# Two statistics stages in one kernel: sums moved to TensorE, results on 128 partitions, first loads of the next stage issued earlier

**Profile.** One profiled execution on the slowest core, in us unless ns is written; L12 is line 12 of the kernel. 1 busy time (PEld: TensorE's weight loads), 2 busy tenths in 40 slices (PEclk: granted clock), 3 DMA queues, 4 the chain that ended last, 5 costly groups with the idle time before them and its releaser, 6 DMA issues. The chain is left out here.

```text
span 13562.5 us, 232173 instructions
## 1 busy us (share of the span) xinstructions
PE 13066.3 (96%) x75776; PEld 10992.0 (81%) x75776; DVE 11161.1 (82%) x14321; ACT 8262.7 (61%) x10990; POOL 4974.3 (37%) x4380
## 2 busy tenths in 40 slices
PE   6999989999998999999999999879999999999999
PEld 5999967777776777777777777579999999999999
DVE  5666657777776888888888888789999999999999
ACT  4777744444443777777777777645555555555555
POOL 1111122222222666666666666423333333333332
PEclk9999999999999999999999999989999999999999
DMA  5999888888887555555555555444444444444443
GB/s 158 258 258 255 246 271 284 276 283 278 281 289 233 131 140 138 140 138 140 139 140 140 141 141 141 113 129 116 126 128 127 114 128 128 128 114 128 128 127 88
DMA packets 1788986, 2327.31 MB, mean 172 GB/s; under 512 B 43521, under 2 KB 1544897, under 8 KB 1739073
## 3 DMA queue, kind: packets, MB, share of 16 engines
q1 hardware_dynamic: 1702658, 1839.83, 45.1%
q0 software_dynamic: 86016, 484.84, 16.2%
HBM read 1507.09 MB, written 817.40 MB: 171 GB/s over the span
## 5 line engine op out<-in xcount | busy, mean ns | idle before, releaser
L77 PE MATMUL e_ps<-e_xh,e_th 128*128 128x480 f32 (+7 forms) x8640 | 2947.9, 341 | 67.8 <-DVE e_xl L1460 67.1
L79 PE MATMUL e_ps<-e_xh,e_tl 128*128 128x480 f32 (+7 forms) x8640 | 2955.2, 342 | 0.0
L78 PE MATMUL e_ps<-e_xl,e_th 128*128 128x480 f32 (+7 forms) x8640 | 2948.1, 341 | 0.0
L1107 DVE TENSOR_REDUCE c_nmax<-c_ps_s 128x2 f32<-128x512 f32 x2048 | 1407.5, 687 | 762.4 <-PE c_ps_s L962 709.5
L1067 ACT ACTIVATE c_prob<-c_ps_s,c_nmax 128x256 f32<-128x256 f32 x4096 | 1716.7, 472 | 407.3 <-DVE c_nmax L1107 379.9
L1398 POOL TENSOR_TENSOR e_g<-e_t 128x3777 f32<-128x3777 f32 x192 | 1246.0, 6489 | 1430.5 <-DVE e_xl L1460 1402.9
L77 PEld LDWEIGHTS e_ps<-e_xh,e_th 128*128 128x128 f32 x8640 | 1621.7, 188 | 156.1 <-DVE e_xl L1460 71.9
L78 PEld LDWEIGHTS e_ps<-e_xl,e_th 128*128 128x128 f32 x8640 | 1623.9, 188 | 86.8
L79 PEld LDWEIGHTS e_ps<-e_xh,e_tl 128*128 128x128 f32 x8640 | 1622.2, 188 | 80.7
L1430 ACT ACTIVATE e_th<-e_g 128x1920 fp32r<-128x1920 f32 x384 | 1584.4, 4126 | 6.2 <-PE e_ps L79 4.1
L1457 DVE TENSOR_TENSOR e_tl<-e_g,e_th 128x1920 fp32r<-128x1920 f32 x384 | 1522.2, 3964 | 8.1 <-ACT e_th L1430 4.7
(11 more groups left out here) (151 smaller groups left out, 27644.0 us busy)
## 6 DMA issues: line engine op xcount, KB each, us to landing
e_t<-kpad POOLq DMA_DIRECT2D x384, 944.8 KB, 10.6
b_t<-in_w POOLq DMA_DIRECT2D x1152, 96.0 KB, 6.0
q<-a_tok SPq DMA_DIRECT2D x32, 3072.0 KB, 17.0
k<-a_tok SPq DMA_DIRECT2D x64, 1536.0 KB, 10.1
v<-a_tok SPq DMA_DIRECT2D x32, 3072.0 KB, 20.0
b_raw_v<-v SPq DMA_DIRECT2D x24, 4096.0 KB, 30.3
b_raw_q<-q SPq DMA_DIRECT2D x24, 4096.0 KB, 18.4
b_raw_k<-k SPq DMA_DIRECT2D x24, 4096.0 KB, 32.0
```

Of the source, the lines that this page charges most:

```text
L77: pe.matmul(out, w_hi, x_hi, start=start, stop=False)
L78: pe.matmul(out, w_hi, x_lo, start=False, stop=False)
L79: return pe.matmul(out, w_lo, x_hi, start=False, stop=stop)
L1107: dve.tensor_reduce(nmax[:, h, :], ps_s[:, h % 2, :].rearrange("p (b t) -> p b t", b=2), AX.X, ALU.max, negate=True).then_inc(maxed, 1)
```

**Starting point.**

| what | value |
|---|---|
| time, median of 3 runs | 13568.33 us (13566.19 to 13575.68) |
| the profiled execution's own time, and its span | 13564.17 us, 13562.5 us |
| TensorE busy, share of the span | 96% |
| VectorE, ScalarE, GpSimd busy | 82%, 61%, 37% |
| statistics load issued, `norm` store issued | 8768.59 us, 8852.41 us |
| first matmul of the long convolution | 8893.27 us |
| VectorE sum of 1024 elements in order (`d_sums`, 128 partitions) | 1.23 us |
| TensorE busy, granted clock, 8770 to 8855 us | 7.54 of 85 us, 0.54 |
| TensorE busy, granted clock, 8940 to 9120 us | 180.00 of 180 us, 1.00 |
| weight load in the long convolution (x8640), mean | 188 ns |

**Task.**

```python
def _gn(v, G=32, eps=1e-5):
    B_, C_, H_, W_ = v.shape
    g = v.reshape(B_, G, C_ // G, H_, W_)
    m = jnp.mean(g, axis=(2, 3, 4), keepdims=True)
    s = jnp.var(g, axis=(2, 3, 4), keepdims=True)
    return ((g - m) / jnp.sqrt(s + eps)).reshape(v.shape)
...
# layer 0: window attention with 5 x 5 depthwise convolutions
x = x + _L0_conv_ref(_gn(x), ...)
# layer 1: k is a 55 x 55 filter for each channel, from a small network
x = x + _L1_conv_ref(_gn(x), ...)      # irfft2(rfft2(x) * rfft2(k)), cut to 64 x 64, + bias * x
```

**Modification.** The statistics stage is called inside the long convolution's, once `e_raw` and `e_t` are allocated, and issues the first load of `e_raw` behind the statistics, and those of `e_t` once the statistics have landed. The statistics come in two loads of 16 images each. The means of the four parts are summed by four accumulating matmuls on each half, with a stride of six elements, and so are the sums of squares. VectorE takes the mean off the parts, ScalarE squares them. Matmuls with these as weights and one column as the other operand then put the 1,024 results on 128 partitions x 8 columns, where the variance and the root are worked out, and matmuls with a spread identity (`d_members`) bring them to 96 partitions, from where they are stored. In the long convolution the first unit's low part of the filter (`e_tl`) comes ahead of the normalising.

```diff
...
-def stats1_phase(nc, a, stats, norm):
+def first_rows(t, g):
+    return t[bass.ds(g, 1), :, :, :, :].rearrange("o p b h n -> (o p) (b h n)")
+
+
+def filter_rows(kpad, c, u):
+
+    row = kpad[bass.ds(c, 1), :]
+    return bass.AP(tensor=row.tensor, offset=row.offset + u, ap=[[U55, HEIGHT], [1, TL55]])
+
+
+def stats1_phase(nc, a, stats, norm, x1, kpad, raw, t, landed, t_landed):
+
 
 
     G = NORM_GROUPS
-    BG = IMAGES * G
+    FOURS = IMAGES // 4
+    PARTS4 = [(h, e) for h in range(2) for e in range(2)]
+    HG = G // 2
+    HC = HG * PER_NORM
...
+        members = sb("d_members", [P, P, PER_NORM])
+        dev = sb("d_dev", [P, 4, IMAGES * G])
+        mean = sb("d_mean", [P, IMAGES * G])
+        squares = sb("d_squares", [P, IMAGES * G])
...
+        def part(o, h, e, image, images):
+
+            return view(st[:, :], (2 * image + h) * G * 6 + 3 * e + o, [[2 * G * 6, images], [6, G]])
 
         @block.sync
         def _(sp):
-            sp.dma_start(st[:, :], stats.rearrange("p b h n -> p (b h n)")).then_inc(loaded, 16)
-            sp.wait_ge(steps, STEP_VAR + 7)
-            sp.dma_start(norm.rearrange("(o c) k b -> o (c k b)", o=1),
-                         rows[:, :, :, :, :].rearrange("o g c k b -> o (g c k b)")).then_inc(stored, 16)
-            sp.wait_ge(stored, 16)
+            sp.dma_start(ident[:, :], a["ident"]).then_inc(id_loaded, 16)
+            for c in range(2):
+                half = slice(c * IMAGES // 2, (c + 1) * IMAGES // 2)
+                sp.dma_start(st[:, c * HALVES * G * 3:(c + 1) * HALVES * G * 3],
+                             stats[:, half, :, :].rearrange("p b h n -> p (b h n)")).then_inc(loaded[c], 16)
+            sp.dma_start(raw[0][:, :], first_rows(x1, 0)).then_inc(landed[0], 16)
+            sp.wait_ge(rowed, 1)
+            for h in range(2):
+                sp.dma_start(norm[h * HC:(h + 1) * HC, :, :], rows[:, h, :, :]).then_inc(stored, 16)
+            sp.wait_ge(stored, 32)
 
         @block.gpsimd
         def _(pool):
-            pool.memset(ones[:, :], 1.0).then_inc(oned, 1)
+            pool.memset(part_weight[:, :], 1.0 / (4 * P)).then_inc(weighted, 1)
+            pool.memset(ones[:, :], 1.0).then_inc(weighted, 1)
+            pool.memset(same[:, :], 1.0 / P).then_inc(weighted, 1)
+            pool.memset(count[:, :], float(PER_NORM * WH // 2)).then_inc(weighted, 1)
+            pool.wait_ge(loaded[1], 16)
+            for p in range(2):
+                for u in range(PW):
+                    pool.dma_start(t[p][u * HEIGHT:(u + 1) * HEIGHT, :], filter_rows(kpad, p, u)).then_inc(t_landed[p], 16)
 
         @block.tensor
         def _(pe):
-            pe.wait_ge(oned, 1)
-            for n, (src, after) in enumerate(((sums, 2), (var, STEP_DEV))):
-                pe.wait_ge(steps, after)
-                for c in range(2):
-                    m = pe.matmul(ps[:, 2 * n + c, :], ones[:, :], flat(src)[:, c * 512:(c + 1) * 512],
-                                  start=True, stop=True)
-                m.then_inc(summed, 1)
+            pe.wait_ge(weighted, 4)
+            for c in range(2):
+                pe.wait_ge(loaded[c], 16)
+                for k, (h, e) in enumerate(PARTS4):
+                    m = pe.matmul(ps_mean[:, c, :], part_weight[:, :], part(1, h, e, c * IMAGES // 2, IMAGES // 2),
+                                  start=k == 0, stop=k == 3)
+                m.then_inc(averaged, 1)
+                for k, (h, e) in enumerate(PARTS4):
+                    m = pe.matmul(ps_squares[:, c, :], ones[:, :], part(2, h, e, c * IMAGES // 2, IMAGES // 2),
+                                  start=k == 0, stop=k == 3)
+                m.then_inc(totalled, 1)
+
+            pe.wait_ge(mean_sb, 2)
+            for j in range(FOURS):
+                pe.matmul(ps_once[:, j:j + 1], mean[:, j * P:(j + 1) * P], same[:, :], start=True, stop=True)
+            pe.wait_ge(squares_sb, 2)
+            for j in range(FOURS):
+                pe.matmul(ps_once[:, FOURS + j:FOURS + j + 1], squares[:, j * P:(j + 1) * P], same[:, :],
+                          start=True, stop=True)
+            for c in range(2):
+                pe.wait_ge(squared, c * 4 + 4)
+                for j in range(c * FOURS // 2, (c + 1) * FOURS // 2):
+                    for k in range(4):
+                        m = pe.matmul(ps_once[:, 2 * FOURS + j:2 * FOURS + j + 1], dev[:, k, j * P:(j + 1) * P],
+                                      count[:, :], start=k == 0, stop=k == 3)
+            m.then_inc(summed, 1)
+            pe.wait_ge(membered, 1)
+            pe.wait_ge(steps, 8)
+            for h in range(2):
+                for b in range(4):
+                    own = members[:, b * G + h * HG:b * G + (h + 1) * HG, :].rearrange("p g c -> p (g c)")
+                    m = pe.matmul(ps_rows[0:HC, h, b * 2 * FOURS:(b + 1) * 2 * FOURS], own,
+                                  both[:, :, :].rearrange("p k j -> p (k j)"), start=True, stop=True)
+            m.then_inc(spread, 1)
 
         @block.scalar
         def _(act):
-            act.wait_ge(steps, STEP_VAR)
-            act.activation(flat(dev), flat(var), ACT.Sqrt).then_inc(rooted, 1)
+            for c in range(2):
+                for k in range(4):
+                    act.wait_ge(centred, c * 4 + k + 1)
+                    own = dev[:, k, c * 512:(c + 1) * 512]
+                    act.activation(own, own, ACT.Square).then_inc(squared, 1)
+                act.wait_ge(averaged, c + 1)
+                act.activation(mean[:, c * 512:(c + 1) * 512], ps_mean[:, c, :], ACT.Copy).then_inc(mean_sb, 1)
+                act.wait_ge(totalled, c + 1)
+                act.activation(squares[:, c * 512:(c + 1) * 512], ps_squares[:, c, :], ACT.Copy).then_inc(squares_sb, 1)
+            act.wait_ge(steps, 2)
+            act.activation(root[:, :], var[:, :], ACT.Sqrt).then_inc(rooted, 1)
...
+            dve.wait_ge(id_loaded, 16)
+            dve.tensor_copy(members[:, :, :], view(ident[:, :], 0, [[1, P], [0, PER_NORM]])).then_inc(membered, 1)
+            for c in range(2):
+                dve.wait_ge(averaged, c + 1)
+                for k, (h, e) in enumerate(PARTS4):
+                    dve.tensor_tensor(dev[:, k, c * 512:(c + 1) * 512].rearrange("p (b g) -> p b g", g=G),
+                                      part(1, h, e, c * IMAGES // 2, IMAGES // 2),
+                                      ps_mean[:, c, :].rearrange("p (b g) -> p b g", g=G),
+                                      ALU.subtract).then_inc(centred, 1)
             dve.wait_ge(summed, 1)
...
+            step(dve.tensor_reduce(var[:, :], view(ps_once[:, :], FOURS, [[1, FOURS], [FOURS, 2]]), AX.X, ALU.add))
+            step(dve.tensor_scalar(var[:, :], var[:, :], 1.0 / NORM_COUNT, EPS, ALU.mult, ALU.add))
+            dve.wait_ge(rooted, 1)
+            step(dve.reciprocal(both[:, 0, :], root[:, :]))
+            newton(dve, step, both[:, 0, :], var[:, :], root[:, :])
+            step(dve.tensor_tensor(both[:, 1, :], ps_once[:, 0:FOURS], both[:, 0, :], ALU.mult))
+            assert done[0] == 8
+            dve.wait_ge(spread, 1)
             for h in range(2):
...
+                m = dve.tensor_copy(rows[:, h, :, :].rearrange("p k (j b) -> p k j b", b=4),
+                                    view(ps_rows[0:HC, h, :], 0, [[FOURS, 2], [1, FOURS], [2 * FOURS, 4]]))
+            m.then_inc(rowed, 1)
...
-def long_phase(nc, a, x1, norm, kpad, out):
+def long_phase(nc, a, stats, x1, norm, kpad, out):
...
+        t = [sb(f"e_t{i}", [P, TL55]) for i in range(2)]
+        landed = [sem(f"e_landed{i}") for i in range(2)]
+        t_landed = [sem(f"e_t_landed{i}") for i in range(2)]
+
+        stats1_phase(nc, a, stats, norm, x1, kpad, raw, t, landed, t_landed)
...
-                src = x1[bass.ds(g, 1), :, :, :, :].rearrange("o p b h n -> (o p) (b h n)")
-                sp.dma_start(raw[i][:, :], src).then_inc(landed[i], 16)
+                if not (first and i == 0):
+                    sp.dma_start(raw[i][:, :], first_rows(x1, g)).then_inc(landed[i], 16)
...
+                    pool.dma_start(t[p][u * HEIGHT:(u + 1) * HEIGHT, :], filter_rows(kpad, c, u)).then_inc(t_landed[p], 16)
...
-            for p in range(2):
-                load(p, p)
...
-            def lower(gg, j, s):
+            def lower(gg, j, s, made=False):
+                n = gg * (2 * UNITS * STEPS) + 2 * (UNITS * j + s)
+                if not made:
+                    lower_taps(gg, j, s)
+                dve.wait_ge(hi, n + 2)
+                dve.tensor_tensor(xl[s][:, :], (xs, xn[1], xn[0])[s][:, :], xh[s][:, :].bitcast(F32),
+                                  ALU.subtract).then_inc(lo, 1)
+
+            def lower_taps(gg, j, s):
                 n = gg * (2 * UNITS * STEPS) + 2 * (UNITS * j + s)
                 dve.wait_ge(hi, n + 1)
                 dve.tensor_tensor(taps(tl[s][:, :]), matrices(j % 2, s), taps(th[s][:, :].bitcast(F32)),
```

(63 more changed lines are left out.)

**After the run.** About level: a run takes 0.39% less time than it did.

The changed kernel takes 13517.86 us (median of 6 runs, 13509.67 to 13529.85) against 13570.78 us for the kernel before (6 runs, 13566.19 to 13581.48): a ratio of 0.9961, with a 95% interval of 0.9948 to 0.9974, so 52.9 us less by the medians, and 35 to 71 us less by the interval. The profiled execution took 13509.67 us (span 13508.0 us).

What follows compares the result with a forecast made beforehand. The serial way to the long convolution's first matmul sets the end, TensorE being busy from there. Ends at 10, 30, 58 and 68 us lead to that matmul at about 82, not 124.7: 42 us less, 13526 us, range 13508 to 13547.

Steps and rivals of the forecast that it cites:

- first load: Start of the statistics stage: the statistics come in halves, the first in at about 10 us.
- wide matmuls: Statistics stage, TensorE: 16 matmuls of 512 columns, 1.88 us each at the low clock, half at the high; 20 us, ending at about 30.
- one-column matmuls: Statistics stage, TensorE: 48 matmuls in two passes each, 96 weight loads; 23 to 38 us, say 28, ending at 58.
- tail and store: End of the statistics stage: small steps on 8 columns, the spreading and the store take 10 us, ending at 68.
- start of the long convolution: Before its first matmul: copy and difference end 7.3 us in, normalising and the rest take 6.5; first matmul at about 82.
- the new limit of the statistics: Statistics stage: TensorE limits it in place of VectorE, with the first matmul of the long convolution 42 us earlier.
- its route to a slower kernel: Wide matmuls: sixth-element reads double TensorE's time at the low clock; 60 plus 38 us, first matmul about 132, 13577 us; slower: 0.02.
- Nothing later changes: After the first matmul of the long convolution: no change, as that stage stays bound by TensorE.

**Why the prediction was right, and where its terms missed.**

The forecast was 13526 us, 42 us less, from a first matmul of the long convolution at 82 us after the start of the statistics stage instead of at 124.7. The kernel took 13517.86 us, and the first matmul came at 82.1. The path and the way to the gain were right; that the 82 us came out to a tenth is luck, as five misses cancelled: first load +1.1 us, wide matmuls +8.8, one-column matmuls -8.7, tail and store -2.2, start of the long convolution +1.1.

**The cause of the gain.** Nothing else runs beside this stage, and TensorE is busy from that first matmul to the end, so the time follows the matmul. Two independent gains bring it forward by 42.6 us. The early loads of x1's rows and of the filter give about half: put alone into the kernel before, they brought the matmul from 124.7 to 101.6 us, as the first load of `norm` then landed 4.5 us after its issue and not 27.6. The results on 128 partitions give the other half: the new statistics without the early loads brought it to 102.8 us. In the statistics stage the way from the totals to the store fell from 26.2 to 5.3 us.

**The sums on TensorE gave nothing.** The prediction called TensorE the new limit of the statistics in place of VectorE. That was so, TensorE worked from 11.1 to 59.1 us of the stage; but the exchange itself was no gain. The prediction's own terms have the one-column matmuls end at 58 us, and the kernel before read its totals at 57.7; it set its terms against the whole 66 us of VectorE's steps and did not make this comparison. Measured, the totals were ready after 59.2 us. With VectorE's chain put back and all else kept, the kernel took 13524.42 us (ratio to the kernel before 0.9967, interval 0.9955 to 0.9978; the changed kernel's is 0.9961), and the first matmul came at 80.5 us. It was the stride that took the gain away: with the reads side by side, as told next, the totals were ready after 46.7 us.

**The 16 wide matmuls: 28.8 us, not 20.** The prediction had one of them take 1.88 us at the low clock and half of that at the high one. The halving is the step that failed. One of the two instructions of such a matmul took 0.90 us (7.49 or 7.34 us for eight, less the overlap of the last), at a granted clock of 0.50 and at 1.00 alike. The read of every sixth element set the rate: with the same matmuls on elements side by side, the 16 took 15.6 us, and a group of eight instructions 3.60 us instead of 7.34 at a clock of 1.00. The prediction held this effect only as its route to a slower kernel, and priced it there at 60 us, twice what was measured, together with a clock that stays low. (The terms of that route add up to 132 us, 7.3 us more than before, so to a time of about 13576 us and not 13577.) The Trainium skill, in "SBUF — State Buffer", section "Door 1: The DMA port swizzle", says that f32 reads may be strided without cost up to 4 elements, and that each access in a new 16-byte line pays. By that rule a stride of 6 pays, and the trace agrees at a clock of 1.00 (0.90 us against 0.43); at 0.50 it paid little (0.90 against 0.86 us for the matmuls of the kernel before, which read elements in order).

**The 48 one-column matmuls: 19.3 us, not 28.** The estimate put the weight loads one behind the other, 0.34 us each at the low clock and 0.19 at the high one, and added a matmul to each. In the trace a load overlaps the matmul and also the next load: a pass comes every 0.215 us at a granted clock of 0.50 (13.79 us for 64), although one load lasts 0.33. This miss and that of the wide matmuls, -8.7 and +8.8 us, cancel, and their sum of 48 us held by luck.

**The narrow tail and the store: 7.8 us, not 10**, from the end of the one-column matmuls to the issue of the norm load.

**The start of the long convolution: 15.1 us, not 14.** The prediction had VectorE's `e_tl` done after 7.3 us, as 3.63 us of work. It took 6.03 us and ended at 9.8, while GpSimd's `e_g` ran beside it until 6.5 us; what followed took 5.3 us and not 6.5. With the order of before, `e_tl` behind the normalising, it begins after `e_g` has ended and is 3.67 us long, and the whole way is 14.5 us. This fits the shared port of the Trainium skill, "SBUF — State Buffer", section "SBUF: two separate sides", by which the second of the two engines' instructions waits for the first: the trace agrees, as `e_tl` ended 3.4 us after `e_g`, about its 3.6 us alone. No run took `e_g` away, so that cause is supported by the timing and not isolated.

**Nothing later changes, said the prediction**, and this was nearly so: 4669.2 us from the first matmul to the end before, 4666.3 after. The five profiles with the narrow statistics lie at 4665.5 to 4666.3, the two with the wide ones at 4669.2 and 4670.3. These 3 us belong to the result. They do not come at the start of the long convolution: matmul for matmul, counted from its first, the changed kernel is 0.4 us behind after 490 us, 1.3 us ahead after 1940 and 3.0 us ahead at the end. What makes them stays open. The medians differ by 52.9 us, the way to the first matmul and this by 45.5. In the two profiles another 8.9 us lie ahead of the stage, where the code is the same and the start of the stage scattered by 25 us between profiles. So the 7 us of the medians that are left are read as scatter, and the interval of 35 to 71 us holds 45.5.

**What to carry to other kernels.**

Where a short serial stage stands between long ones, cut it at its first issue, its store and the first matmul behind it, and compare those times, not the totals, which here scatter as much as the terms (the stage itself scattered by about 2 us). Results that lie replicated on all partitions are worth spreading over the partitions before the last steps: that shortened 26 us to 5, while moving the sums to another engine, with its strided reads, moved nothing. Before summing strided data on TensorE, price the stride: with reads side by side, which sum other elements here, the first matmul came 12.5 us earlier. Storing the six statistics as six planes would allow such reads, but that kernel was not tried, nor what such a store costs.

**What the runs showed of the hardware.**

A matmul instruction that reads every sixth f32 element took 0.90 us for 512 columns at either clock, and one that reads them side by side about 0.43 us at the high clock and 0.86 us at the low one.

One-column matmuls did not hold the clock, although the engine counts as busy all the time. The busy time of each engine in three stretches of the changed kernel (the one-column matmuls; columns: stretch, length, PE, PEld, DVE, ACT, POOL, granted clock, DMA share, GB/s):

```profile
8798.65:8801.50 2.85, 2.85 (x18) 2.16 (x16) 0.00 (x0) 1.72 (x2) 0.00 (x0) 0.90 1.00 212
8801.60:8805.00 3.40, 3.40 (x17) 3.40 (x18) 0.00 (x0) 0.06 (x1) 0.00 (x0) 0.50 1.00 213
8805.00:8818.80 13.80, 13.80 (x65) 13.72 (x65) 0.00 (x0) 0.00 (x0) 0.00 (x0) 0.50 0.05 12
```

The clock was 0.50 (1.2 GHz) in the first 6.3 us of the wide matmuls and 1.00 (2.4 GHz) in the rest of them, and it fell to 0.50 among the one-column ones, with TensorE busy all through. With the first loads of the long convolution put back to its start the same fall came one group of 16 later, so 16 passes took 1.93 us in that run and 3.55 us here. The loads are not the reason: with them in the stage and only `e_tl` in its old place, the 16 passes took 1.93 us too. At the high clock's rate the last 64 passes would take an estimated 7.7 us (64 / 16 x 1.93) instead of 13.8. The Trainium skill, "TensorE: Matmul & The Clock Gate", section "What's actually happening", says that the clock follows recent activity; the trace agrees that it moves between two levels, and here it fell without a gap in the busy time.
